# GpSimd's program of the second part, written by groups instead of by positions

### What does this kernel compute?

```python
x = x + tanh(g_xattn[0]) * _L0_xattn_ref(_layernorm(x), ctx_768, ...)   # 16 heads, LoRA
x = x + tanh(g_ffn[0])   * _L0_ffn_ref(_layernorm(x), ...)              # 8 experts, top 2 of a token
x = x + tanh(g_xattn[1]) * _L1_xattn_ref(_layernorm(x), ctx_768, ...)   # one head
x = x + tanh(g_ffn[1])   * _L1_ffn_ref(_layernorm(x), ...)              # MLP 128 -> 512 -> 128, quantised weights + LoRA
return x                                                                # x: (32, 128, 128) float32
```

### Which lines change?

GpSimd no longer walks through the positions. Its program is a loop over the groups: for group g it issues the four second reads of group g+1, then the attention root of group g, then the four first reads of group g+1, with the MLP root of group g-1 between the second and the third of them. The waits for the stored tiles and for the free buffer `y2` move into a function of their own, in front of a group's second reads. The first group's second reads now precede its first reads. No other engine's program is changed.

```diff
+                def stored_and_free(g):
+
+                    for i in range(2):
+                        pool.wait_ge(y_stored[i], 16 * ((tiles_before(g) + 1 - i) // 2))
+                    if g > 1:
+                        pool.wait_ge(a_var, g - 1)
+
                 def gather(g, n, b):
 
-                    if n == 0 and b == 0:
-                        for i in range(2):
-                            pool.wait_ge(y_stored[i], 16 * ((tiles_before(g) + 1 - i) // 2))
-                        if g > 1:
-                            pool.wait_ge(a_var, g - 1)
                     rows = bass.IndirectOffsetOnAxis(ap=kept.slot_of[:, g, n * GB + b:n * GB + b + 1], axis=0)
...
-                for s in range(PLAN.POSITIONS):
-                    for g in PLAN.groups(PLAN.out, s):
-                        root(g, m_mv, m_veps, m_rstd, m_var, m_root)
-                    for g in PLAN.groups(PLAN.stat, s):
-                        root(g, a_mv, a_veps, a_rstd, a_var, a_root)
-                    for g in range(GROUPS):
-                        if PLAN.gather[g] <= s < PLAN.gather[g] + GB:
-                            for i in range(2):
-                                k = 2 * (s - PLAN.gather[g]) + i
-                                gather(g, k // GB, k % GB)
+                def gather_second(g):
+                    stored_and_free(g)
+                    for b in range(GB):
+                        gather(g, 1, b)
+
+                def attention_root(g):
+                    root(g, a_mv, a_veps, a_rstd, a_var, a_root)
+
+                def mlp_root(g):
+                    root(g, m_mv, m_veps, m_rstd, m_var, m_root)
+
+                gather_second(0)
+                for b in range(GB):
+                    gather(0, 0, b)
+                for g in range(GROUPS):
+                    ahead = g + 1 < GROUPS
+                    if ahead:
+                        gather_second(g + 1)
+                    attention_root(g)
+                    for b in range(GB):
+                        if b == GB // 2 and g:
+                            mlp_root(g - 1)
+                        if ahead:
+                            gather(g + 1, 0, b)
+                mlp_root(GROUPS - 1)
```

### What does the profiler show before the change?

One profiled execution on the slowest core, in us unless ns is written; L12 is line 12 of the kernel. 1 busy time (PEld: TensorE's weight loads), 2 busy tenths in 40 slices (PEclk: granted clock), 3 DMA queues, 4 the chain that ended last, 5 costly groups with the idle time before them and its releaser, 6 DMA issues. The chain is left out here.

```text
span 864.4 us, 13977 instructions
## 1 busy us (share of the span) xinstructions
PE 780.4 (90%) x4413; PEld 651.6 (75%) x4413; DVE 623.6 (72%) x1888; ACT 527.6 (61%) x952; POOL 408.1 (47%) x639
## 2 busy tenths in 40 slices
PE   5979999999999999999999997879997879797986
PEld 4769888888888888888888886758776667676754
DVE  3678989889888889898898883148786654666542
ACT  0756666766666666667666654357675756566561
POOL 0025355757566556656565563300025545663630
PEclk9999999999999999999999997579999979899999
DMA  7623014224224233242242003477677545421220
GB/s 179 185 63 113 28 43 139 82 61 138 82 94 118 76 101 108 68 140 82 57 142 72 33 34 82 127 274 254 228 231 233 153 142 171 110 48 32 50 55 26
DMA packets 47457, 96.27 MB, mean 111 GB/s; under 512 B 13828, under 2 KB 29767, under 8 KB 42471
## 3 DMA queue, kind: packets, MB, share of 16 engines
q1 hardware_dynamic: 39511, 86.88, 32.8%
q0 software_dynamic: 7680, 8.43, 4.3%
q10 hardware_dynamic: 192, 0.06, 0.0%
HBM read 73.51 MB, written 46.52 MB: 139 GB/s over the span
## 5 line engine op out<-in xcount | busy, mean ns | idle before, releaser
L1060 POOL TENSOR_TENSOR prob<-expd,inv 128x464 f32<-128x464 f32 (+1 forms) x256 | 144.7, 585 | 167.5 <-DVE inv L860 156.5
L607 PEld LDWEIGHTS acc<-vals,probT 120*128 120x128 f32 x1024 | 134.1, 191 | 7.4 <-issue 0.9
L607 PE MATMUL acc<-vals,probT 120*128 120x128 f32 x1024 | 135.2, 275 | 0.7 <-issue 0.7
L775 ACT ACTIVATE vals<-val_ps 116x512 f32<-116x512 f32 x128 | 76.4, 597 | 83.1 <-PE val_ps L555 83.0
L850 DVE TENSOR_TENSOR keys_lo<-key_ps,keys_hi 128x464 fp32r<-128x464 f32 x123 | 78.0, 634 | 38.6 <-ACT keys_hi L791 32.9
L797 ACT ACTIVATE expd<-shifted 128x480 f32<-128x480 f32 x128 | 77.0, 602 | 31.7 <-DVE shifted L870 31.7
L870 DVE TENSOR_TENSOR shifted<-score_ps,top 128x464 f32<-128x464 f32 (+1 forms) x256 | 92.4, 403 | 4.3
L1598 DVE TENSOR_TENSOR hid_lo<-hid,hid_hi 128x512 fp32r<-128x512 f32 x92 | 63.4, 691 | 43.0 <-ACT hid_hi L1537 41.1
L562 PE MATMUL probT_ps<-ident,prob 128*120 128x128 f32 x512 | 79.9, 278 | 16.2 <-POOL prob L1060 14.9
L857 DVE TENSOR_REDUCE total<-expd 128x4 f32<-128x464 f32 (+1 forms) x256 | 89.8, 392 | 4.6 <-ACT expd L797 3.3
L1535 ACT ACTIVATE hid<-hid_ps,w 128x512 f32<-128x512 f32 x92 | 63.3, 689 | 48.6 <-PE hid_ps L1431 45.2
(11 more groups left out here) (334 smaller groups left out, 1777.9 us busy)
## 6 DMA issues: line engine op xcount, KB each, us to landing
w<-expert_rows SPq DMA_DIRECT2D x23, 1026.5 KB, 5.8
slot_outputs<-in_x SPq DMA_DIRECT2D x96, 211.0 KB
expert_rows<-expert_split SPq DMA_DIRECT2D x16, 512.0 KB, 3.7
xs<-slot_rows SPq DMA_DIRECT2D x23, 258.0 KB, 2.7
slot_outputs<-yo SPq DMA_DIRECT2D x23, 256.0 KB, 2.1
slot_rows<-in_x SPq DMA_DIRECT2D x15, 258.0 KB, 3.4
vals<-vipa_scratch SPq DMA_DIRECT2D x128, 8.0 KB
expert_in<-in_w1T SPq DMA_DIRECT2D x8, 256.0 KB, 2.7
```

Of the source, the lines that this page charges most:

```text
L607: mm = nc.tensor.matmul(acc[:, b * DIM:(b + 1) * DIM], probT[:, h * TOK:(h + 1) * TOK], vals[s % 2][:, h * DIM:(h + 1) * DIM], start=(s == ...
L775: nc.scalar.activation(vals[u % 2][0:ORG, :], val_ps[0:ORG, :], ACT.Copy).then_inc(vals_ready, 1)
L1060: op = nc.gpsimd.tensor_tensor(out, part, bcast(inv[:, u % 2, seg, :], n), ALU.mult)
```

### How long did it take before?

| | |
|---|---|
| median of 3 runs | 867.65 us (860.25 to 868.31) |
| profiled execution, its own time | 866.15 us |
| its span | 864.4 us |
| granted TensorE clock | 0.952 of full speed |
| PE busy | 780.4 us (90% of the span) |
| DVE busy | 623.6 us (72%) |
| ACT busy | 527.6 us (61%) |
| POOL busy | 408.1 us (47%) |

### Did it help?

Change in run time: +2.5%.

The changed kernel took 886.25 us (median of 4 runs, 882.75 to 891.28), against 866.66 us for the kernel before in the runs compared with it (4 runs, 860.25 to 868.31). The ratio, estimated from the single runs, is 1.0248, with a 95% interval of 1.0207 to 1.0288: the change makes the kernel slower. The medians differ by 19.6 us, which is 2.26% and lies inside that interval. The profiled execution had a span of 885.0 us, 20.6 more than before.

What follows compares the result with a forecast made beforehand. From about 642 us, the in-order chain of GpSimd's attention root, VectorE's normalisation and TensorE's transposes was taken to set the time. Stalls of 4.7 + 7.8 + 2 less 1.5 us saved gave 13 us: 881 us, range 871 to 890.

Steps and rivals of the forecast that it cites:

- the predicted 13 us: Whole kernel: net slowdown, 4.7 (group 5) + 7.8 (group 6) + 2 (end) - 1.5 (earlier reads).
- Group 5: Attention root behind tile 20's store and four reads: ends at 791.1, normalisation started at 786.36, 4.7 us later.
- Group 6: Attention root behind tile 22's store and four reads ends at 822.2; about 7.8 us count, as TensorE came at 815.51.
- The end: MLP root of group 6 falls behind group 7's attention root and holds the MLP normalisation: some 2 us, an estimate.
- The early groups: Attention roots now wait for the store of tile 2g+10, which is long done there; no cost in the sum.
- The gain of 1.5 us from earlier reads: Reads issued earlier take away VectorE's short waits for them: an estimated 1.5 us saved.
- The way out that was given: TensorE's three-chunk lead and light tail MLP jobs absorb both stalls: 866 us; chance of within 1%: 0.20.

### Why was the prediction right in its main mechanism, and which steps missed?

The prediction was 881 us with a range of 871 to 890; 886.25 us were measured. The time lies in the range, but the predicted 13 us stand against a measured 19.6: the width of the range, and no term of the sum, covered the rest. The main cause of the slowdown is the one that it named: GpSimd runs its program in order, and the change puts roots, which VectorE and then TensorE wait for, behind reads that themselves wait for the store of a later tile. With both kinds of roots put back in front of the reads, and all else of the change kept, the kernel took 866.72 us, a ratio of 1.0013 (0.9987 to 1.0039) to the kernel before. VectorE's waits for roots were 4.2 us before the change and 25.5 us after it.

**Group 5, predicted 4.7 us.** VectorE stood 4.20 us before that normalisation, and a kernel with only the waits for the stores ahead of the root, and the reads behind it, had no such wait. TensorE's idle time before the transpose behind it grew from 2.74 to 7.21 us. The stall was priced rightly. The step left out that TensorE was slower after it: the work from this transpose to the next MLP transpose took 8.65 us before (granted clock 0.80) and 9.72 us after (0.72), 1.1 us more.

**Group 6, predicted 7.8 us.** The prediction held the root's end, at 822.2 us, against TensorE's arrival at its transpose, at 815.51. That difference is 6.7 us; 7.8 comes out only with the 1.1 us of the normalisation between the two, which the prediction does not name. VectorE stood 9.22 us, and TensorE 7.71 us, as its timeline in the changed kernel shows, where before the change it came to the same transpose at 815.34 us with no idle time (before first, then after):

```profile
815.34 0.60 PE L1417 MATMUL turn_ps<-ident,xn 128*128 128x128 f32 x4
```

```profile
832.88 1.08 PE L1417 MATMUL turn_ps<-ident,xn 128*128 128x128 f32 x4 [7.71 <-DVE xn L1666]
```

The stall itself was right. What the step left out is the granted clock behind it. From the start of this transpose to the next MLP normalisation it took 820.65 - 815.34 = 5.3 us before, and 841.12 - 832.88 = 8.2 us after, 2.9 us more for the same work. These are the busy times of that stretch in each kernel, before first (window, its length, PE, PEld, DVE, ACT, POOL busy with instructions, granted clock, DMA share, GB/s):

```profile
815.30:820.60 5.30, 5.30 (x37) 4.25 (x36) 1.13 (x2) 3.20 (x4) 4.22 (x3) 1.00 0.20 25
```

```profile
824.90:832.90 8.00, 0.29 (x2) 0.05 (x1) 1.11 (x4) 0.69 (x1) 6.27 (x7) 0.75 0.12 33
832.90:841.10 8.20, 8.20 (x37) 6.18 (x38) 1.15 (x2) 2.83 (x4) 6.71 (x6) 0.62 0.20 24
```

TensorE did the same 37 multiplications in 8.20 instead of 5.30 us, at a mean granted clock of 0.62, so a good part of them at the lower level of 1.2 GHz instead of 2.4 GHz, after 8 us in which it was busy for 0.29 us and in which the mean fell to 0.75. The Trainium skill, page "TensorE: Matmul & The Clock Gate", section "What's actually happening", says that the clock has just these two levels and is at the lower one after idleness; the trace agrees, as far as means over a stretch can (1.00 without the stall, 0.62 behind it). So a stall of TensorE was to be priced at its length and the slow stretch behind it: 7.7 + 2.9 us here.

**The end, predicted 2 us for the MLP root of group 6 behind the attention root of group 7.** VectorE waited 2.82 us there. The idea was right, the size a little low: the attention root starts only when its own statistics are ready, and both roots then follow. But the last MLP normalisation started 22.2 us late and the kernel ended 20.6 us late, so 1.6 us of the delay were made good at the end (granted clock 0.92 in the last 22 us before, 0.96 in the last 21 us after).

**The early groups, predicted to cost nothing because "that store is long done".** This is the step that failed. In group 0 VectorE stood 7.39 us instead of 1.85. The store was not long done: GpSimd waited 1.63 us for it before the four reads of group 1. But that wait and the reads put the root off by only 1.4 us, since GpSimd had ended the reads at 664.2 us and the input was ready at 662.8. The root started only at 671.8, after an idle time that nothing in the profile explains. In the kernel before there is such a gap too:

```profile
654.64 0.95 POOL L1742 DMA_INDIRECT y_second<-slot_outputs,slot_of_token  x1 [0.30 <-issue]
664.28 0.25 POOL L1746 TENSOR_SCALAR a_veps<-a_mv 128x4 f32<-128x4 f32 x1 [8.69 <-issue]
```

```profile
659.38 0.99 POOL L1744 DMA_INDIRECT y_second<-slot_outputs,slot_of_token  x1 [1.63 <-DMA slot_outputs<-yo]
...
671.76 0.25 POOL L1748 TENSOR_SCALAR a_veps<-a_mv 128x4 f32<-128x4 f32 x1 [7.54 <-issue]
```

Before (first) it began at 655.6, at the end of the reads, and most of it ran while the root waited for its input until 661.0; the profile calls it "issue", and the prediction passed over it. The change moved its start behind four more reads. In groups 1 to 4 the roots behind the reads cost VectorE nothing new, though GpSimd waited for stores there too (2.74 us in group 1). With only this first group in the changed order, and all late roots ahead of the reads, the kernel took 871.44 us against 865.94 for the kernel before on the same chip, 5.5 us more; with a throw-away add and power placed over 70 us earlier, behind the reduction over partitions, it took 865.41 us, with the reads still in front of the root. The gap then stood ahead of the throw-away pair (8.02 us), where it delays nobody. So the prediction put the first group at nothing, and in this kernel it was worth 5.5 us.

**The gain of 1.5 us from earlier reads.** The waits for them in groups 6 and 7 (0.55 and 0.86 us) are gone in the changed kernel, but the kernel with both roots ahead was not faster than before, so no gain reached the end where it could be seen alone.

**The way out that was given, TensorE's lead absorbs the stalls, for 866 us.** It absorbed 9.22 - 7.71 = 1.5 us in group 6 and nothing in group 5.

**The sum.** How late the changed kernel's profiled execution ran against the one before, at each place, adds up to its 20.6 us: 4.1 us at group 4 (of which 2.3 were there before the change acts), 4.5 for the stall of group 5, 1.1 for the slower clock behind it, 7.9 for the stall of group 6 by TensorE's start, 2.9 for the clock behind that, and 0.1 from there to the end. The two stalls of the late groups, 12.4 us, are the prediction's 12.5. What it lacked is the first group and the clock, 4.0 us; its 2 us for the end and its gain of 1.5 us left no trace in the total. How much of the total is the first group's stays open within 1.8 us (what this pair of executions had kept of it at group 4) and 5.5 us (the kernel with that group alone in the changed order).

One more cause was hidden in the changed kernel. With the attention root of every group, and no MLP root, put in front of the second reads, the kernel still took 877.11 us, 1.33% over the kernel before (0.87 to 1.79%), because the MLP root of group 5 then held VectorE for 5.12 us behind the store of tile 22; in the changed kernel VectorE did not wait for this root, as the larger stall just before it had covered the delay.

### What carries over to other kernels?

In an in-order engine, write down for each instruction that others wait for what the latest event is that everything in front of it waits for. Late in a pipeline that event moves past the consumer, although the same order is free early on (in this kernel it was free in groups 1 to 4). Then undo such a fault root by root and look at the waits again: the first repair, of the attention roots, brought back 9 us and uncovered a wait of 5 us that had not been there. And read an idle time that the profile puts down to no one ("issue") as work that may begin only when the engine comes to that instruction. Here whatever was put in front pushed it onto the consumer, while a throw-away pair in an idle stretch took it away.

### What did the runs show of the hardware?

**A one-time cost on GpSimd.** The first add after the reduction over partitions came 7.2 us or more after GpSimd got to it, wherever it stood. Where its input was ready by then it was 7.54 us in the changed kernel, 7.19 with only the first group changed, and 7.69 and 8.02 ahead of the throw-away pair. Where the input came later, the gap was 8.69 us in the kernel before, 9.77 with the attention roots ahead and 9.20 with only the waits for the stores ahead; there the add started 3.3, 2.0 and 1.2 us behind its input. With both kinds of roots ahead the input came 10.1 us after GpSimd got there, and the add followed it within 0.1 us, so the cost runs beside the wait. Indirect DMA issues in between neither paid nor removed it. In the gap of the changed kernel (664.3 to 671.7 us) the profile has no packet on the queues that bring instructions. The same two operations had run in the first part of the kernel (at 118.6 us in the kernel before) and later roots follow their input within 0.2 us, so it is not the first use in the program. The Trainium skill, "GPSIMD Engine Reference", section 2.1 "Instruction dispatch", says that the first call to a freshly loaded kernel of the engine pays for a load of code that no instruction of the profile shows, about 6 us. The gap here looks like it and is longer, but what fills it is not shown. That the reduction brings it about was not tried either: a kernel without the reduction was not run.

**Landing times of the first group's reads vary.** In the seven kernels with the adding reads last, VectorE's wait for the reads of group 0 was between 1.31 us (the changed kernel) and 8.13 us (the one with both kinds of roots ahead), in the kernel before, with them first, 1.78 us. The execution with 8.13 us was the slowest of the ten of its kernel (869.16 us against a median of 866.72). What the landing hangs on stays open.
